# A norm's chain moved to GpSimd, Gelus taken from SBUF at once, and a turn of full width

## What was changed

The Newton steps that make the norm's reciprocal root (`newton`, 3 rounds of 3 operations on one column) are made on GpSimd instead of VectorE, with GpSimd's own guess and rounds (`rsqrt_guess`, `rsqrt_rounds`, 3 rounds of 4 operations), and so is the factor `lm`; a clamp of the sums of squares moves to GpSimd too. The six blocks of gates are copied out of PSUM with their bias by ScalarE (`keep_gates`), and the Gelu is then taken from SBUF, in one operation for the five full blocks and one for the last. All gates now go through `ps[1]`, and the first four blocks of the other half (`all_up`) are made there without a wait for the Gelu. The normed input and the hidden blocks lie in the tile of the similarities, which is idle then. The array that holds the two parts of the maxima is 128 columns wide, zero but for two, and the matmul that turns it and the copy out of PSUM have 128 rows instead of two. The slots of most of branch two's steps are renumbered.

```diff
-            "mp": [sb(f"top_parts{i}", [P, 2], BF16) for i in range(2)],
+            "mp": [sb(f"top_parts{i}", [P, P], BF16) for i in range(2)],
-        pe.matmul(out[0:2, 0:P], t["mp"][n % 2][:, :], t["ident16"][:, :], start=True, stop=True).then_inc(s["filled"], 1)
+        pe.matmul(out[:, 0:P], t["mp"][n % 2][:, :], t["ident16"][:, :], start=True, stop=True).then_inc(s["filled"], 1)
-        act.activation(t["mrow"][n % 2][0:2, :], bank(("M", n))[0:2, 0:P], ACT.Copy).then_inc(s["emptied"], 1)
+        act.activation(t["mrow"][n % 2][:, :], bank(("M", n))[:, 0:P], ACT.Copy).then_inc(s["emptied"], 1)
...
-PE_X_TURN, PE_K_DOT, PE_Q_DOT, PE_V_DOT, PE_Q_TURN, PE_K_TURN = 0, 4, 6, 8, 20, 24
-PE_SIMS, PE_S_TURN, PE_PV, PE_O_TURN, PE_WO, PE_SHIFT = (28, 36), (42, 46), (50, 52), 56, 58, 62
-PE_H_TURN, PE_GATES, PE_EARLY, PE_LATE, PE_DOWN = 5, (8, 10), (12, 13), (16, 18), (21, 22)
-ACT_XT, ACT_K, ACT_Q, ACT_V, ACT_QT, ACT_KT = 1, 5, 7, 9, 21, 25
-ACT_EXPS, ACT_ST, ACT_OT, ACT_NORM, ACT_HT, ACT_GELU = ((32, 33), (40, 41)), (43, 47), 57, 3, 6, 14
-DVE_SSQ, DVE_TOPS, DVE_SUMS, DVE_SCALE, DVE_X1 = 12, (32, 40), 45, 56, 62
-DVE_STATS, DVE_GATE_EARLY, DVE_GATE_LATE, DVE_X2 = 2, 20, 21, 26
-POOL_SEAM, POOL_ROPE, POOL_NORMS, POOL_Q, POOL_K = 0, 4, (13, 14), (15, 16, 17), (18, 19, 20, 21)
+PE_X_TURN, PE_K_DOT, PE_Q_DOT, PE_V_DOT, PE_Q_TURN, PE_K_TURN = 0, 4, 8, 16, 23, 25
+PE_SIMS, PE_S_TURN, PE_PV, PE_O_TURN, PE_WO = (28, 36), (44, 48), (52, 54), 58, 60
+PE_SHIFT, PE_H_TURN, PE_GATES, PE_LAST_GATES, PE_UP, PE_LAST_UP, PE_DOWN = 1, 9, (11, 12), 14, 16, 20, (21, 24)
+ACT_XT, ACT_K, ACT_Q, ACT_V, ACT_QT, ACT_KT = 1, 5, 9, 18, 24, 26
+ACT_EXPS, ACT_ST, ACT_OT = ((32, 33), (40, 41)), (45, 49), 59
+ACT_NORM, ACT_HT, ACT_GATES, ACT_LAST_GATES, ACT_GELU = 7, 10, 13, 15, 16
+DVE_SSQ, DVE_TOPS, DVE_SUMS, DVE_SCALE, DVE_X1 = 13, (32, 40), 45, 58, 63
+DVE_STATS, DVE_GATE, DVE_LAST_GATE, DVE_X2 = 4, 20, 22, 27
+POOL_SEAM, POOL_ROPE, POOL_NORMS, POOL_Q, POOL_K = 0, 2, (14, 15), (16, 17, 18), (19, 20, 21, 22)
+POOL_FACTORS = 5
...
+    f["hT"], f["full"] = f["s"][:, 0, :].rearrange("p (c n) -> p c n", n=P), f["s"][:, 1:4, :].rearrange("p a n -> p (a n)")
+    f["hh"] = [f["full"][:, q * P:(q + 1) * P] for q in range(FULL)] + [f["last"][:, :]]
...
     def q_turn(i):
         pe.wait_ge(s["v_copied"], i + 1)
         if i:
-            pe.wait_ge(s["gated"], NFC * (i - 1) + NFC - PER)
+            pe.wait_ge(s["gated"], NFC * i)
...
+    def last_gates(j):
+        pe.wait_ge(s["gates_kept"], NFC * j + PER)
+        for q in range(PER, NFC):
+            mm = up(ps[1], q - PER, 1, q)
+        mm.then_inc(s["last_gates"], 1)
+
+    def all_up(j):
+
+        pe.wait_ge(s["gates_kept"], NFC * (j + 1))
+        for q in range(PER):
+            mm = up(ps[1], q, 0, q)
+        mm.then_inc(s["up"], 1)
+
+    def last_up(j):
+        if j + 1 < NWIN:
             pe.wait_ge(s["v_copied"], j + 2)
         for q in range(PER, NFC):
-            mm = up(ps[0], q - PER + 2 * (1 - part), part, q)
...
-    def late(j, half):
-        if half == 0:
-            pe.wait_ge(s["gelu"], NFC * j + PER)
-        for q in (2 * half, 2 * half + 1):
-            mm = up(ps[1], q, 0, q)
...
+    def keep_gates(j, q0, q1):
+
+        if q0 == 0:
+            act.wait_ge(s["gates"], j + 1)
+            if j:
+                act.wait_ge(s["down"], j)
+        else:
+            act.wait_ge(s["last_gates"], j + 1)
+        for q in range(q0, q1):
+            mc = FC[q][1]
+            act.activation(f["hh"][q][0:mc, :], ps[1][0:mc, (q - q0) * P:(q - q0 + 1) * P], ACT.Identity,
+                           bias=f["b1"][0:mc, 1, q:q + 1]).then_inc(s["gates_kept"], 1)
+
     def gelu(j):
-        act.wait_ge(s["gates"], j + 1)
-        if j:
-            act.wait_ge(s["down"], j)
-        for q, (c0, mc) in enumerate(FC):
-            src = ps[1][0:mc, q * P:(q + 1) * P] if q < PER else ps[0][0:mc, (q - PER) * P:(q - PER + 1) * P]
-            act.activation(f["hh"][0:mc, q, :], src, ACT.Gelu, bias=f["b1"][0:mc, 1, q:q + 1]).then_inc(s["gelu"], 1)
+        act.wait_ge(s["gates_kept"], NFC * (j + 1))
+        act.activation(f["full"][:, 0:FULL * P], f["full"][:, 0:FULL * P], ACT.Gelu).then_inc(s["gelu"], 1)
+        act.activation(f["last"][0:REST, :], f["last"][0:REST, :], ACT.Gelu).then_inc(s["gelu"], 1)
...
-        dve.wait_ge(s["sq_sums"], 2 * i + 1)
-        dve.tensor_scalar(f["ssq"][:, :], f["ssq"][:, :], 1e-24, None, ALU.max).then_inc(s["sq_sums"], 1)
...
-        dve.tensor_scalar(f["mv"][:, 1:2], f["mv"][:, 1:2], EPS, -0.5, ALU.add, ALU.mult).then_inc(s["ln_rstd"], 1)
-        newton(dve, f["lr"][:, :], f["mv"][:, 1:2], f["lt"][:, :], s["ln_rstd"], ROOT_OPS * j + 1)
-        dve.wait_ge(s["ln_rstd"], ROOT_OPS * (j + 1))
-        dve.scalar_tensor_tensor(out=f["lm"][:, :], in0=f["mv"][:, 0:1], scalar=-1.0, in1=f["lr"][:, :],
-                                 op0=ALU.mult, op1=ALU.mult).then_inc(s["ln_mean"], 1)
+        dve.tensor_scalar(f["mv"][:, 1:2], f["mv"][:, 1:2], EPS, None, ALU.add).then_inc(s["ln_var"], 1)
...
         if step == 0:
-            pool.wait_ge(s["sq_sums"], 2 * i + 2)
+            pool.wait_ge(s["sq_sums"], i + 1)
             if i:
                 pool.wait_ge(s["exps"], FH * i)
+            pool.tensor_scalar(f["ssq"][:, :], f["ssq"][:, :], 1e-24, None, ALU.max).then_inc(s["ssq"], 1)
+            pool.wait_ge(s["ssq"], i + 1)
             rsqrt_guess(pool, rinv[:, :], f["ssq"][:, :], s["rinv"], RSQRT_OPS * i)
...
+    def norm_factors(j):
+
+        pool.wait_ge(s["ln_var"], j + 1)
+        if j:
+            pool.wait_ge(s["normed"], j)
+        rsqrt_guess(pool, f["lr"][:, :], f["mv"][:, 1:2], s["ln_rstd"], RSQRT_OPS * j)
+        rsqrt_rounds(pool, f["lr"][:, :], f["mv"][:, 1:2], f["lt"][:, :], s["ln_rstd"], RSQRT_OPS * j, range(3))
+        pool.wait_ge(s["ln_rstd"], RSQRT_OPS * (j + 1))
+        pool.tensor_scalar(f["lm"][:, :], f["mv"][:, 0:1], -1.0, f["lr"][:, :], ALU.mult,
+                           ALU.mult).then_inc(s["ln_mean"], 1)
```

More of the change, by code:

```diff
@@ L791, in split_top @@
         dve.wait_ge(s["top"], 4 * n + 4)
+        if n == 0:
+            dve.wait_ge(s["consts_set"], 1)
         if n >= 2:
@@ L855, in pool_attend @@
     pool.memset(t["pole"][:, :], POLE * SHRINK)
-    for row in t["mrow"]:
-        pool.memset(row[:, :], 0.0)
+    for parts in t["mp"]:
+        pool.memset(parts[:, :], 0.0)
     pool.memset(t["minus"][:, :], 0.0).then_inc(s["consts_set"], 1)
@@ L885 @@
 QKV_LOADS, MLP_LOADS = 16 * (DC + 6), 16 * (DC + 2 * DC + 3 + 2 * NFC)
-PE_X_TURN, PE_K_DOT, PE_Q_DOT, PE_V_DOT, PE_Q_TURN, PE_K_TURN = 0, 4, 6, 8, 20, 24
-PE_SIMS, PE_S_TURN, PE_PV, PE_O_TURN, PE_WO, PE_SHIFT = (28, 36), (42, 46), (50, 52), 56, 58, 62
-PE_H_TURN, PE_GATES, PE_EARLY, PE_LATE, PE_DOWN = 5, (8, 10), (12, 13), (16, 18), (21, 22)
-ACT_XT, ACT_K, ACT_Q, ACT_V, ACT_QT, ACT_KT = 1, 5, 7, 9, 21, 25
-ACT_EXPS, ACT_ST, ACT_OT, ACT_NORM, ACT_HT, ACT_GELU = ((32, 33), (40, 41)), (43, 47), 57, 3, 6, 14
-DVE_SSQ, DVE_TOPS, DVE_SUMS, DVE_SCALE, DVE_X1 = 12, (32, 40), 45, 56, 62
-DVE_STATS, DVE_GATE_EARLY, DVE_GATE_LATE, DVE_X2 = 2, 20, 21, 26
-POOL_SEAM, POOL_ROPE, POOL_NORMS, POOL_Q, POOL_K = 0, 4, (13, 14), (15, 16, 17), (18, 19, 20, 21)
-SP_LOAD, SP_QKV, SP_WO, SP_MLP, SP_STORE = 0, 14, 60, 26, 28
+PE_X_TURN, PE_K_DOT, PE_Q_DOT, PE_V_DOT, PE_Q_TURN, PE_K_TURN = 0, 4, 8, 16, 23, 25
[8 more added lines that the diff above has]
+POOL_FACTORS = 5
+SP_LOAD, SP_QKV, SP_WO, SP_MLP, SP_STORE = 0, 18, 62, 28, 30
 def ffn_tensors(nc, ctx):
@@ L917, in ffn_tensors @@
          "st": sb("ln_stats", [P, 2, 6]), "mv": sb("ln_mv", [P, 2]), "lr": sb("ln_rstd", [P, 1]),
-         "lm": sb("ln_mean", [P, 1]), "hn": sb("hn", [P, D]), "hT": sb("hT", [P, DC, P]),
-         "hh": sb("hidden", [P, NFC, P]), "x2": [sb(f"x2_{i}", [P, D]) for i in range(2)],
+         "lm": sb("ln_mean", [P, 1]), "hn": sb("hn", [P, D]), "last": sb("hidden_last", [P, P]), "x2": [sb(f"x2_{i}", [P, D]) for i in range(2)],
          "ps": [ctx.enter_context(nc.psum_tensor(f"second_ps{i}", [P, G], F32)) for i in range(2)]}
@@ L928 @@
 FFN_SEMS = """w_qkv w_wo w_mlp x_in0 x_in1 stored0 stored1
[L929 to L932, removed]
+    x_turned q_dot k_dot v_dot qk_turned sims s_turned weighed o_turned proj shifted h_turned gates last_gates up last_up down
+    xT qk_squared v_copied qk_T exps s_T o_T normed h_T gates_kept gelu
+    sq_sums ssq rinv tops neg_top rs_inv o_scaled x1 ln_stats ln_agg ln_var ln_rstd ln_mean gated x2
+    consts_set seam roped q_rot k_rot"""
 CONSTS_SET = 8
+Q_STEPS, K_STEPS = 3, 4
 def window(i):
@@ L1076, in q_turn @@
         if i:
-            pe.wait_ge(s["gated"], NFC * (i - 1) + NFC - PER)
-        pe.wait_ge(s["q_rot"], i + 1)
+            pe.wait_ge(s["gated"], NFC * i)
+        pe.wait_ge(s["q_rot"], Q_STEPS * (i + 1))
         turn(0)
@@ L1082, in k_turn @@
         pe.wait_ge(s["qk_T"], 2 * i + 1)
-        pe.wait_ge(s["k_rot"], i + 1)
```

(103 more changed lines are left out.)

## The program it belongs to

```python
sq = attn * attn                       # attn = q k^T, q and k from a dense layer of their own
w = softmax(sq / (nsum - 2.0 * sq + EPS))
x1 = (w @ v) @ wo + bo
```

```python
h = shift_token(x)                     # half of the columns come from the row before
q, k, v = split(h @ wqkv)              # q and k normalised per head, scaled, rotated
x = x + local_attention(q, k, v) @ wo
h = shift_token(x)
h = (h - mean(h)) / sqrt(var(h) + 1e-05) * lg + lb
a, g = split(h @ w1 + b1)              # 682 columns each: five blocks of 128 and one of 42
x = x + (a * gelu(g)) @ w2 + b2
```

## Where the time went without the edit

| | before |
|---|---|
| time, median of 3 runs (range) | 8752.94 us (8745.92 to 8760.66) |
| profiled execution, its span | 8792.55 us, 8790.8 us |
| PE busy | 7742.5 us (88%) |
| DVE (VectorE) busy | 7896.9 us (90%) |
| ACT (ScalarE) busy | 6636.0 us (75%) |
| POOL (GpSimd) busy | 6995.4 us (80%) |
| chain that ended last, by engine | PE 36%, DVE 34%, issue 17%, ACT 10%, POOL 2% |
| mean granted TensorE clock | 0.949 |

### Its profile

How to read it: one execution, slowest core, us unless ns; L and a number is a source line. 1 busy time by engine, 2 the same in 40 slices (tenths; PEclk the granted TensorE clock), 3 DMA queues, 4 the chain that set the end, 5 groups by cost and what they waited for, 6 DMA issues and landing times.

```text
span 8790.8 us, 190984 instructions
## 1 busy us (share of the span) xinstructions
PE 7742.5 (88%) x70400; PEld 5049.2 (57%) x70400; DVE 7896.9 (90%) x12807; ACT 6636.0 (75%) x13687; POOL 6995.4 (80%) x5886
## 2 busy tenths in 40 slices
PE   5588989999998898899898889889988988999898
PEld 3245555565555555555555556555555655555555
DVE  7589999999998998999899999989999999999996
ACT  3377777777787787787777778878877777877775
POOL 4388888888788888888878878878888888888785
PEclk7689999999999999999999999999999999999999
DMA  3600000000000000000000000000000000000002
GB/s 87 164 25 6 16 6 15 7 6 15 7 14 7 15 7 6 15 7 14 7 16 25 6 15 7 14 7 6 14 7 15 7 14 6 7 14 7 8 6 82
DMA packets 311177, 160.69 MB, mean 18 GB/s; under 512 B 219534, under 2 KB 305124, under 8 KB 308196
## 3 DMA queue, kind: packets, MB, share of 16 engines
q1 hardware_dynamic: 310244, 148.46, 6.1%
HBM read 85.48 MB, written 62.91 MB: 17 GB/s over the span
## 4 chain that ended last, share of the span: by engine, by line
PE 36%; DVE 34%; issue 17%; ACT 10%; POOL 2%; DMA 0%; DVEq 0%; SPq 0%; ACTq 0%; POOLq 0%
DVE weights L785 13%; PE rotating_ps L645 9%; DVE inverse_ps L775 8%; PE out_ps L660 5%; PE second_ps L1166 5%; PE rotating_ps L631 4%; PE rotating_ps L649 4%; PE second_ps L1049 3%; DVE inverse_ps L766 3%; ACT weights_T L716 2%; PE second_ps L1203 2%; ACT weights L699 2%; DVE f_ln_tmp L94 2%; DVE f_ln_tmp L92 1%; DVE f_ln_rstd L96 1%
## 5 line engine op out<-in xcount | busy, mean ns | idle before, releaser
L716 ACT ACTIVATE weights_T<-rotating_ps 128x512 f32<-128x512 f32 x4096 | 2454.7, 599 | 1310.6 <-PE rotating_ps L649 1282.7
L847 POOL TENSOR_TENSOR pair<-weights 128x1024 f32<-128x1024 f32 x1024 | 2420.7, 2364 | 1000.2 <-ACT weights L707 369.4
L699 ACT ACTIVATE weights<-rotating_ps,score_unit 128x512 f32<-128x512 f32 x4096 | 2827.7, 691 | 37.1 <-PE rotating_ps L631 37.0
L645 PE MATMUL rotating_ps<-ident,weights 128*128 128x128 f32 x16384 | 2661.6, 286 | 131.3 <-ACT weights_T L716 98.0
L645 PEld LDWEIGHTS rotating_ps<-ident,weights 128*128 128x128 f32 x16384 | 1866.7, 145 | 810.2 <-ACT weights_T L716 312.3
L631 PE MATMUL rotating_ps<-k_stack,q_stack 128*128 128x512 bf16 x4096 | 1607.7, 393 | 563.2 <-ACT weights_T L716 536.8
L758 DVE RECIPROCAL inverse_ps<-oct 128x256 f32<-128x256 f32 x1024 | 1802.5, 1760 | 193.5 <-POOL oct L853 109.9
L785 DVE CUSTOM_DVE_ANT_1 weights<-weights,inverse_ps,row_top 128x1024 f32<-128x1024 f32 x1536 | 1902.4, 1239 | 13.7
L841 POOL TENSOR_SCALAR weights<-weights 128x1536 f32<-128x1536 f32 x1024 | 1512.6, 1477 | 221.8 <-ACT weights L699 143.3
L649 PE MATMUL rotating_ps<-top_row,minus_ones 128*128 128x512 bf16 x4096 | 1576.7, 385 | 0.0
L775 DVE TENSOR_TENSOR inverse_ps<-inverse_ps,pair 128x512 f32<-128x512 f32 x2048 | 1428.2, 697 | 127.4 <-DVE row_top L785 2.7
(11 more groups left out here) (208 smaller groups left out, 8205.9 us busy)
## 6 DMA issues: line engine op xcount, KB each, us to landing
scratch_qstack<-part SPq DMA_DIRECT2D x128, 128.0 KB
scratch_kstack<-part SPq DMA_DIRECT2D x128, 128.0 KB
k_stack<-scratch_kstack SPq DMA_DIRECT2D x16, 1024.0 KB, 5.1
q_stack<-scratch_qstack SPq DMA_DIRECT2D x512, 32.0 KB, 1.8
scratch_values<-values SPq DMA_DIRECT2D x16, 512.0 KB, 7.4
head_values<-scratch_values SPq DMA_DIRECT2D x16, 512.0 KB, 5.9
f_rope_in<-in_rope SPq DMA_DIRECT2D x64, 128.0 KB, 2.2
x_tiles<-in_x SPq DMA_DIRECT2D x8, 512.0 KB, 7.5
```

The source lines that it names most:

```text
L645: pe.matmul(out[:, j * P:(j + 1) * P], w[n % NW][:, c * P:(c + 1) * P], const["ident"][:, :], start=(j == 0), stop=False, is_transpose=Tru ...
L699: act.activation(w[n % NW][:, j * G:(j + 1) * G], bank(("S", 8 * n + j))[:, :], ACT.Square, scale=keep["unit"][:, tile, h:h + 1]).then_inc ...
L716: act.activation(pt[m % NPT][:, :], bank(("T", m))[:, :], ACT.Exp).then_inc(s["emptied"], 1)
L847: pool.tensor_tensor(pair[:, :], d[:, 0:Q2], d[:, Q2:HALF], ALU.mult).then_inc(s["pairs"], 1)
```

## Expected

VectorE was taken to set the pace in most of each 130.92 us window, TensorE for some 45 us. Terms 7.6 + 2 + 1.5 - 2 = 9.1 us, times 64 windows, 582 us: 8170 us, 8020 to 8420 in 8 of 10 cases.

## Measured

Run time went down by 3.4%.

| | before | after |
|---|---|---|
| time, median (range) | 8752.44 us (8745.92 to 8760.66) | 8451.57 us (8447.75 to 8452.56) |
| ratio, 95% interval | | 0.9655 (0.9638 to 0.9672) |
| mean granted TensorE clock | 0.949 | 0.972 |

The change takes 301 us off, 3.45%, 4.7 us for each of the 64 windows. The forecast was 582 us: right in direction, twice too large.

A forecast was written before the change was run, and what follows sets the result against it.

The forecast's parts named there:

- The norm's steps and the clamp leave VectorE: Branch two's norm on VectorE: Newton steps of 6.8 us and a clamp of 0.85 us leave it, saving 7.6 us a window.
- GpSimd's added work and six copies on ScalarE: Fourteen small GpSimd operations, 4.2 us a window, and six ScalarE copies, about 2.4 us; 2 us charged to the path.
- The Gelu's stop and the clock: Feed-forward part: ScalarE's 4.2 us Gelu stop shortens, 2 us off the path; TensorE's clock gives back about 1.5 us.
- The clock: TensorE's granted clock, 0.89 over the 45 us stretch after such stops; shorter stops should give back about 1.5 us a window.
- The full-width turn costs next to nothing: Turning the row of maxima at full width was claimed to cost next to nothing.
- The way in which it could end slower: Norm queues on GpSimd behind attention products, VectorE waits: about 1.5 us a window worse, 8850 us; chance of slower 0.07.

## Afterwards

### Why the prediction was right in direction and too large

The main cause of the gain is that the norm's Newton steps left VectorE: put back alone they cost 205 us, moved alone they give 182 us, of 301 us. The rest, 112 us alone, is the Gelu taken from SBUF and the order and slots around it. The main cause of the miss is that the time freed on VectorE, 436 us, was counted as time of the kernel.

- **The norm's steps and the clamp leave VectorE, 7.6 us a window on the engine that bounds: the step that failed.** The time freed was sized well: VectorE's busy time fell by 6.8 us a window (436 us). What was wrong is that all of it was counted as time of the kernel. With the steps moved alone, VectorE was busy for 433 us less and the kernel took 182 us less, 2.8 us a window; in the changed kernel they are worth 205 us, 3.2 us a window. In the kernel before, the stop held up TensorE for less than VectorE: TensorE stood for 3.9 us in the window shown, where VectorE's steps took 6.8 us, and for 201 us over the kernel. TensorE (88% busy) and GpSimd (80%) were close behind VectorE (90%), and once the stop was shortened, other waits took over. With the steps moved alone, VectorE's wait for the up-projection rose from 187 to 306 us, its part of the chain fell from 34% to 7%, and TensorE's rose from 36% to 56%. With the whole change, VectorE's wait for GpSimd's products rose from 110 to 297 us. The clamp's part can't be seen: with the steps back on VectorE the kernel took 0.9889 of the time before, and with the clamp and the narrow row of maxima put back as well 0.9872, with intervals that overlap.
- **GpSimd's added work and six copies on ScalarE, 2 us a window on the path: near for GpSimd, not measured for the copies.** Without the twelve Newton operations on GpSimd the kernel took 8334.12 us, 1.30 points less, 1.8 us a window. Added back to the 3.2 us a window that the move gives net in the changed kernel, its gross gain is some 5 us, an estimate from these two runs, where the prediction had 6.8 us for the steps.
- **The Gelu's stop and the clock, 2 + 1.5 = 3.5 us a window: twice too large.** With the Gelu from SBUF and the new order and slots alone, the copies among them, the kernel took 1.28% less, 1.75 us a window. The stop went as forecast and more than that: the 270 us (4.2 us a window) that TensorE waited behind the table loads are gone, and the 201 us behind the norm too, by the new slots. But TensorE then waited 237 us for VectorE's maxima, which it had hardly waited for before, and 102 us more in short waits.
- **The clock.** In the stretch around the norm and the second product it was 1.00 where it had been 0.89, so it did come back; the mean went from 0.949 to 0.972. TensorE's busy time for the same 70400 matmuls fell by 148 us, 2.3 us a window. How much of that became time of the kernel was not separated.
- **The full-width turn costs next to nothing: nothing in the runs speaks against it.** With the narrow array the kernel took 8454.53 us, against 8451.57 us; the ratios to the kernel before, 0.9627 and 0.9655, have intervals that overlap.
- **The way in which it could end slower** did come up in its first half: the norm's steps queued on GpSimd behind a block of products, and VectorE's wait for GpSimd grew. Only 85 us of that growth go with the steps: with them back on VectorE it was still 212 us, against 110 us before. It ate part of the gain, not all. With the steps called ahead of that block, GpSimd waited 190 us for VectorE's statistics, and the kernel took 8588.78 us. Whether GpSimd's load or the norm's delay costs more stays open.

Each term was read as if the others stayed as they were on the chain. They were terms of different engines that alternate within a window, and each engine that became free ran into a wait for another.

### What to carry to other kernels

Where three engines are busy for 80 to 90% of the span, time freed on the busiest is not time of the kernel: here 433 us less busy time of VectorE became 182 us. Before such work is moved, look up how long the other engines stand still for it, and what each of them waits for next: here TensorE's own waits behind the norm were 201 us, and VectorE's largest wait, for the up-projection, took over. And an operation that is put on an engine that runs its program in order must come when its input is there: one slot too early cost some 141 us, more than the 114 us that twelve of the fourteen operations cost where they stood.

### What the runs showed of the hardware

Operations of VectorE on a single column with two inputs in SBUF wait for GpSimd's operation that is running, and the wait is recorded as their own duration: in the kernel before, each of the 320 that took over 0.4 us ends within 0.04 us of the end of a GpSimd operation. Over the whole kernel before (line, shape: ns min/median/max), the tile of the norm's root gives:

```profile
L92 DVE TENSOR_TENSOR f_ln_tmp<-f_ln_rstd,f_ln_mv x192: 159/464/2218, 575.2 to 8703.0; 128x1 f32<-128x1 f32 x192
L87 DVE TENSOR_SCALAR f_ln_rstd<-f_ln_mv x64: 153/154/156, 575.0 to 8701.6; 128x1 int32<-128x1 int32 x64
```

The same tile in the changed kernel, on GpSimd:

```profile
L75 POOL TENSOR_TENSOR f_ln_tmp<-f_ln_rstd,f_ln_mv x192: 189/189/193, 582.2 to 8366.0; 128x1 f32<-128x1 f32 x192
```

The operation with two inputs in SBUF is stretched up to fourteen times on VectorE, the one with a single input of the same width never (153 to 156 ns); on GpSimd it always takes 0.19 us. So a chain of tiny steps beside a busy GpSimd was cheaper on GpSimd: 3.9 us there, against 6.8 us.

The Trainium skill, "SBUF — State Buffer", section "Who interferes with whom", says that a VectorE instruction with two SBUF inputs contends with a GpSimd instruction that reads SBUF, and one with at most one SBUF input outside the two-port modes does not. The traces agree for operations on one column: 2218 ns at most for the first kind, 156 ns for the second, and ends that fall on the end of GpSimd's operation to within 0.02 us.

Two further operations of VectorE wait like this. The clamp, with one input of 16 columns, took 174 to 2286 ns in the kernel before, and the 27 of 64 that took over 0.4 us each end with an operation of GpSimd; in which mode it ran no trace here shows. The operation that makes `f_ntop`, from the maxima of the local attention (128x4, two inputs), took 0.57 us on average before and 0.93 us in the changed kernel, where 62 of 128 took over 0.4 us and each of these ends with an operation of GpSimd. So part of the contention moved instead of going away: ScalarE waits 100 us for `f_ntop`, where it waited 10 us.
